# Attention's head loop on five engines: a hardware loop of ten rounds, or 32 heads written out

## The chip, the cores and the metric

The kernel runs on one core of a Trainium2 chip. The core has five engines, each with its own instruction stream: TensorE (PE; its weight loads are listed as PEld), VectorE (DVE), ScalarE (ACT), GpSimd (POOL) and SyncE (SP, which here only issues DMAs). They meet only at semaphores. The metric is the device time of one execution in microseconds.

## The reference, cut to what matters

Two transformer layers with adaptive layer norm. The first has linear attention and a mixture of eight experts, the second has softmax attention and a product-key memory. The change touches only the softmax attention of the second layer (x is 2 x 2048 x 256, 16 heads of 16 channels):

```python
scores = jnp.einsum('bqhd,bkhd->bhqk', q, k) * scale
attn = jax.nn.softmax(scores, axis=-1)
out = jnp.einsum('bhqk,bkhd->bqhd', attn, v)
```

With two batches and 16 heads there are 32 pairs, which the kernel calls heads, n = 0 to 31; each has 2048 queries and 2048 keys.

## The kernel before, in words

`build` (L2158) calls one stage after the other. `stage_attention` (L1397) is the one in question; `stage_project` makes its q, k and v ahead of it, and `stage_peer` follows it.

Within a head the exponentials of the scores are taken key tile by key tile: 16 tiles of 128 keys, in four groups of four, called quads here (j = 0 to 3). For each key tile PE makes the scores against all queries (`scores`, L1689, matmuls at L1695), ACT takes the exponential into `t_p` (`exps`, L1626, L1633), and PE weighs v with it (`weigh`, L1699: four products over query blocks, each two matmuls in the trace, so 8 matmuls at L1706 for a key tile, 32 for a quad, 128 for a head). When a head is done ACT copies the sum out of PSUM (L1658) and SP stores it (L1524).

Softmax needs a maximum for each query before the exponentials. These maxima are worked out one head ahead, between the exponentials of the head in hand: PE makes more scores (`maximum`, L1672, matmuls at L1670, and `gain_scores`, L1682), DVE reduces them (`maxima`, L1561, at L1573 and L1569), and ACT prepares `t_gain` (`gains`, L1636, L1641). In the last quad of a head DVE finishes the maxima (`whole`, L1576), PE transposes them, DVE splits them in two parts (`turned`, L1581), and SP writes them by four small DMAs (`rows`, L1499, L1504) as two further rows of `t_q`, which the next head's scores need. SP loads q and k of the head after next (`load`, L1477, 18 DMAs at L1487) and POOL copies v (L1542). So a head is worked on with up to two heads ahead of it started; `ahead` says how many there still are.

The order is written by hand in five functions named `turn(n, i, u, ahead)`, one for each engine, and `turns` (L1445) calls them. There are three slots of buffers (`SLOTS`), so `turns` makes a hardware loop (`Fori`, L1447) of ten rounds with three heads in a round; heads 30 and 31 are written out behind the loop. Inside the loop the head number n holds a register, so every wait for a semaphore's n-th value first works out that value with register instructions, which the trace lists at the line of the wait: at L1677, L1692, L1684, L1701, L1714 and L1750 on PE, at L1567, L1572, L69, L1578 and L1585 on DVE, at L1629, L1632, L1638, L1656 and L1657 on ACT; and SP works out each DMA's address at L1487 and L1524. At the end of a round each engine adds to its counter and branches back (L1447). Heads 30 and 31, and what stands ahead of the loop, have constants there. `wait_alone` (L66) puts a value into a register and waits on that, whether it is a constant or not; DVE uses it ahead of L1569.

Of the kernel before, what the change touches and what calls it, by code (L numbers as in the profile page):

```python
# [44 lines left out]
class Order:  # L45
# [15 lines left out]
    def turn(self, i, start, per):  # L61

        self.base, self.n = i * per + start, 0
# [1316 lines left out]
SLOTS = 3  # L1380
# [16 lines left out]
def stage_attention(k):  # L1397
# [3 lines left out]
    HEADS = B * H  # L1401
# [18 lines left out]
    with ExitStack() as ctx:  # L1420
# [23 lines left out]

        def turns(eng, turn):  # L1445

            with eng.Fori(0, (HEADS - 2) // SLOTS) as i:  # L1447
                for u in range(SLOTS):
                    turn(i * SLOTS + u, i, u, 2)
            for u in range(2):  # L1450
                turn(HEADS - 2 + u, (HEADS - 2) // SLOTS, u, 1 - u)

        def later(i, u, by):
            return i + (u + by) // SLOTS, (u + by) % SLOTS
# [19 lines left out]
        with nc.Block() as block:  # L1474
            @block.sync
            def _(sp):
# [32 lines left out]
                def turn(n, i, u, ahead):  # L1509
# [12 lines left out]
                    for j in range(QB):  # L1522
                        cols = bass.ds(b * S + j * 512, 512)
                        sp.dma_start(k.od_dram[:, bass.ds(hd * DH, DH), cols], o_sb[j * VW:(j + 1) * VW, :]).then_inc(o_out, 16)  # L1524

                turns(sp, turn)
                sp.wait_ge(o_out, STORED * (HEADS + 1))
                for u in range(SLOTS):
                    sp.wait_ge(qk_in[u], 16 * LOADS_PER * ((HEADS - u + SLOTS - 1) // SLOTS))

            @block.gpsimd
            def _(pool):

                for u in range(SLOTS):
                    for half in HALVES:
                        nc.gpsimd.memset(kk[half + 32:half + 64, u, :].bitcast(F32), 1.0).then_inc(ones_ready, 1)
                pool.wait_ge(ones_ready, 2 * SLOTS)
                nc.gpsimd.memset(v[:, :, :, DH:], 1.0).then_inc(v_ones, 1)

                def copy_v(n, u):  # L1540
                    b, hd = n // H, n % H
                    nc.gpsimd.tensor_copy(v[:, u, :, 0:DH], k.v[:, bass.ds(b * KT, KT), bass.ds(hd, 1), :].rearrange("p t o d -> p t (o d)")).then_inc(v_ready, 1)  # L1542

                copy_v(0, 0)
                copy_v(1, 1)

                def turn(n, i, u, ahead):
                    pool.wait_ge(pv_done, n * KT + 2)
                    if ahead >= 2:
                        copy_v(n + 2, (u + 2) % SLOTS)  # L1550

                turns(pool, turn)

            @block.vector
            def _(dve):
# [42 lines left out]
                def turn(n, i, u, ahead):  # L1598
                    for j in range(QUADS):
# [11 lines left out]
                        if there:  # L1611
                            maxima(quad, w, jm, range(3, PER_QUAD), e)

                turns(dve, turn)

                dve.wait_ge(wo_in, 16)
# [651 lines left out]
```

## Time and profile before

| | |
|---|---|
| median of 3 runs | 2849.18 us (2843.46 to 2853.5) |
| profiled execution | 2848.55 us; its span in the trace 2845.4 us |
| granted TensorE clock, mean | 0.896 |
| instructions in the trace | 44051 |
| PE, PEld busy | 2405.7, 1224.7 us |
| DVE, ACT, POOL busy | 1947.2, 1508.7, 477.5 us |

The span is one execution as the profiler saw it. The 3.15 us between the span and the profiled execution's time lie around the program. The attention loop takes from some 1100 us to 2430 us of the span. The share of busy time is over all stages, each with limits of its own, so what the change is worth has to be read in the attention's own stretch. A granted clock of 1 is 2.4 GHz, of 0.5 it is 1.2 GHz; a stretch's figure is a mean.

### The profile page before, as it was taken

Reading aid. Unit: us, or ns where it says so; the run is one execution under the profiler, and the core shown is the slowest. Engines: PE = TensorE matmul, PEld = TensorE weight load, DVE = VectorE, ACT = ScalarE, POOL = GpSimd, SP = SyncE. Lnnn points to the kernel's source line nnn. Section 1 sums busy time; section 2 is a strip of 40 time slices with the busy share of each in tenths; the row PEclk is TensorE's granted clock in tenths of the full one; section 3 lists DMA queues with packets and bytes.
Section 4 is the critical chain, followed back from the end, with each engine's and each line's share of the span. In section 5 each row is a group of like instructions: output and inputs, shape, how many; then the busy total and the mean of one; then the engine's idle time right before and its main releaser. Section 6 shows DMA issues by size and latency. Waiting matters only on the chain. (4 is left out here: it accounts for less than half of the span.)

```text
span 2845.4 us, 44051 instructions
## 1 busy us (share of the span) xinstructions
PE 2405.7 (85%) x12378; PEld 1224.7 (43%) x12379; DVE 1947.2 (68%) x4510; ACT 1508.7 (53%) x1980; POOL 477.5 (17%) x468
## 2 busy tenths in 40 slices
PE   6968699999947748999999999999999999577777
PEld 2558666666624423333333333333333333255555
DVE  4647733333348948878878887888888785488786
ACT  1113111111112215878878887888888789454442
POOL 0013121111143110000000000000000000277675
PEclk8965589999968967999989999999999999889988
DMA  5146211111133351322231321322222230276665
GB/s 171 73 126 215 77 34 44 44 44 44 45 109 132 120 128 27 59 53 39 57 59 30 59 59 31 59 59 47 43 59 47 42 59 24 87 221 205 219 206 177
DMA packets 126115, 244.25 MB, mean 86 GB/s; under 512 B 28902, under 2 KB 69350, under 8 KB 119562
## 3 DMA queue, kind: packets, MB, share of 16 engines
q1 hardware_dynamic: 88682, 147.77, 20.9%
q0 software_dynamic: 27056, 85.09, 10.2%
q10 hardware_dynamic: 10224, 9.31, 1.0%
q8 instruction: 101, 1.65, 0.3%
q14 instruction: 52, 0.43, 0.0%
HBM read 187.67 MB, written 53.37 MB: 85 GB/s over the span
## 5 line engine op out<-in xcount | busy, mean ns | idle before, releaser
L1573 DVE TENSOR_REDUCE t_peak<-t_mx_ps 128x2 f32<-128x1024 f32 (+1 forms) x896 | 936.2, 1069 | 243.5 <-PE t_mx_ps L1670 236.5
L1633 ACT ACTIVATE t_p<-t_sT_ps 128x1024 f32<-128x1024 f32 x1024 | 992.7, 1022 | 156.6 <-PE t_sT_ps L1695 156.1
L1670 PE MATMUL t_mx_ps<-t_k,t_q 48*128 48x512 f32 x1792 | 516.1, 453 | 104.1 <-DVE t_peak L1573 84.8
L1706 PE MATMUL t_pv_ps<-t_p,t_v 128*32 128x512 f32 x4096 | 564.5, 624 | 0.7 <-ACT t_p L1633 0.6
L1695 PE MATMUL t_sT_ps<-t_q,t_k 50*128 50x512 f32 x2048 | 494.8, 455 | 9.2 <-DMA t_q<-t_negT 6.2
L1670 PEld LDWEIGHTS t_mx_ps<-t_k,t_q 48*128 48x128 f32 x1792 | 226.4, 195 | 325.9 <-DVE t_peak L1573 249.7
L1695 PEld LDWEIGHTS t_sT_ps<-t_q,t_k 50*128 50x128 f32 x2048 | 204.2, 190 | 374.6 <-ACT t_p L1633 327.3
L1870 POOL DMA_INDIRECT p_Y<-in_L_table_dram,p_sl x256 | 263.3, 1028 | 240.6 <-DVE p_sl L1955 166.5
L1542 POOL COPY t_v<-v 128x256 f32 (+1 forms) x32 | 12.8, 402 | 1268.6 <-PE t_pv_ps L1706 1268.6
L2135 PE MATMUL p_out_ps<-p_Y,p_diag 128*128 128x256 f32 x512 | 146.0, 449 | 65.9 <-ACT p_diag L2062 65.9
L1641 ACT ACTIVATE t_gain<-t_sT_ps 128x1024 f32<-128x1024 f32 x128 | 131.1, 1024 | 126.9 <-PE t_sT_ps L1670 126.8
L1035 DVE TENSOR_TENSOR e_fuse<-e_u_ps,e_silu 128x512 f32<-128x512 f32 x71 | 49.1, 692 | 206.9 <-PE e_u_ps L969 206.9
L1569 DVE CUSTOM_DVE_ANT_0 t_sums<-t_mx_ps,t_gain 128x512 f32<-128x512 f32 x256 | 174.1, 680 | 0.0
L1706 PEld LDWEIGHTS t_pv_ps<-t_p,t_v 128*32 128x32 f32 x4096 | 81.5, 109 | 186.8 <-issue 174.9
L2135 PEld LDWEIGHTS p_out_ps<-p_Y,p_diag 128*128 128x128 f32 x512 | 116.1, 230 | 105.2 <-issue 45.5
L969 PE MATMUL e_g_ps<-wg,e_xT 128*128 x284 | 138.3, 610 | 0.9 <-DVE e_xT L1030 0.4
L1013 ACT COPY e_y<-e_y_ps 128x256 f32<-128x256 f32 x71 | 26.5, 374 | 205.0 <-PE e_y_ps L978 205.0
L978 PE MATMUL e_y_ps<-wd,e_fuseT 128*128 x568 | 134.3, 379 | 0.9 <-DVE e_fuseT L1039 0.9
L969 PE MATMUL e_u_ps<-wu,e_xT 128*128 x284 | 133.8, 593 | 0.0
L938 POOL DMA_INDIRECT e_x<-h_dram,e_sl x73 | 69.3, 949 | 356.6 <-DVE e_sl L1043 353.7
L2125 PE MATMUL p_sim_ps<-wsim,p_hT 128*128 128x512 f32 x256 | 119.0, 610 | 11.6 <-ACT p_hT L2046 6.8
L978 PEld LDWEIGHTS e_y_ps<-wd,e_fuseT 128*128 128x128 f32 x568 | 107.8, 190 | 45.6 <-issue 34.6
(220 smaller groups left out, 2658.7 us busy)
## 6 DMA issues: line engine op xcount, KB each, us to landing
t_q<-qk_dram SPq DMA_DIRECT2D x192, 128.0 KB, 4.2
t_k<-qk_dram SPq DMA_DIRECT2D x192, 128.0 KB, 6.0
qk_dram<-c_parts SPq DMA_DIRECT2D x32, 512.0 KB, 3.9
ys_dram<-e_y ACTq DMA_DIRECT2D x71, 128.0 KB, 1.7
od_dram<-t_o SPq DMA_DIRECT2D x128, 64.0 KB
od<-od_dram SPq DMA_DIRECT2D x16, 512.0 KB, 6.6
t_kd<-kd_dram SPq DMA_DIRECT2D x192, 32.0 KB, 5.6
x_res<-in_L_attn_x_dram SPq DMA_DIRECT2D x1, 4096.0 KB, 21.2
```

The source lines that it names most:

```text
L969: mm = nc.tensor.matmul(ps[:], XT[:, w, c, :], weight[:, bass.ds(e, 1), c, :], start=(c == 0), stop=(c == DC - 1))
L978: mm = nc.tensor.matmul(y_ps[:, 0:D], fuseT[:, c, :], k.wd[:, bass.ds(e, 1), c, :], start=(c == 0), stop=(c == FC - 1))
L1569: nc.vector.tensor_tensor_reduce(sums[:], mx_ps[:, 2, :], gain[:, jm % 2, GAINING.index(tile), :], 1.0, LOWEST, ALU.add, ALU.max, peak[:, ...
L1573: nc.vector.reduce_max(peak[:, w, at:at + count], mx_ps[:, 0:2, :] if count == 2 else mx_ps[:, 2:3, :], AX.X).then_inc(mx_read, 1)
L1633: nc.scalar.activation(probs[:, kt % 2, hf * 1024:(hf + 1) * 1024].rearrange("p (j n) -> p j n", n=512), sT_ps[:, slot], ACT.Exp).then_inc ...
L1641: nc.scalar.activation(gain[:, jm % 2], sT_ps[:, slot], ACT.Relu).then_inc(e_done, 1)
L1670: return nc.tensor.matmul(to, q[half:half + ROWS, u, m * P:(m + 1) * P], keys[half:half + ROWS, u], start=True, stop=True)
L1695: mm = nc.tensor.matmul(sT_ps[:, slot, j, :], kk[half:half + ROWS + PARTS, u, kt * P:(kt + 1) * P], q[half:half + ROWS + PARTS, u, qb * 51 ...
L1706: mm = nc.tensor.matmul(pv_ps[j * VW:(j + 1) * VW, :], v[:, u, kt, :], probs[:, kt % 2, j * 512:(j + 1) * 512], start=(kt == 0), stop=(kt ...
L1870: nc.gpsimd.indirect_dma_start(Y[:, u, j, :], None, io["L1_table"], bass.IndirectOffsetOnAxis(ap=sl[:, u, j:j + 1], axis=0)).then_inc(y_in ...
L2125: mm = nc.tensor.matmul(sim_ps[:, u % 2, n * 512:(n + 1) * 512], hT[:, c, u * P:(u + 1) * P], k.wsim[:, c, n * 512:(n + 1) * 512], start=( ...
L2135: mm = nc.tensor.matmul(out_ps[:, 0:D], diag[:, v % 2, j, :], Y[:, v, j, D:], start=(j == 0), stop=(j == PH - 1))
```

## The change

`turns` loses its hardware loop. It calls `turn` for all 32 heads in Python, so the whole is written out in each engine's instruction stream, and n, i, u and `ahead` are constants in every call: every wait's value and every DMA's address is a constant. The order of the work on each engine, the buffers, the semaphores and the values waited for are the same.

```diff
         def turns(eng, turn):
 
-            with eng.Fori(0, (HEADS - 2) // SLOTS) as i:
-                for u in range(SLOTS):
-                    turn(i * SLOTS + u, i, u, 2)
-            for u in range(2):
-                turn(HEADS - 2 + u, (HEADS - 2) // SLOTS, u, 1 - u)
+
+            for n in range(HEADS):
+                turn(n, n // SLOTS, n % SLOTS, min(2, HEADS - 1 - n))
```

## Rows read from the trace of the kernel before

**Rows 1.** Busy time by stretch, L1706 alone, one head each: length, busy (count), clock, DMA.

```profile
1101.40:1142.38 40.98, 17.83 (x128) 2.56 (x128) 0.98 0.18 25
1142.38:1182.44 40.06, 17.05 (x128) 2.52 (x128) 1.00 0.32 53
...
1268.85:1309.30 40.45, 17.05 (x128) 2.52 (x128) 1.00 0.28 52
...
1650.11:1690.88 40.77, 17.04 (x128) 2.52 (x128) 1.00 0.26 51
...
2323.80:2363.87 40.07, 17.05 (x128) 2.51 (x128) 1.00 0.30 52
```

**Rows 2.** The same view in nine stretches of three heads, and their sum.

```profile
1434.04:1566.33 132.29, 56.35 (x384) 7.81 (x384) 0.91 0.24 48
...
1818.80:1943.00 124.20, 52.01 (x384) 7.59 (x384) 0.99 0.26 51
...
sum 1141.36, PE 478.49 PEld 68.86; mean PE 53.16 PEld 7.65
```

**Rows 3.** L1447's instructions: how many, min/median/max ns, first and last start.

```profile
L1447 PEldq COMPARE_BRANCH  x10: 83/3367/3857, 1218.5 to 2359.8; - x10
...
L1447 DVEq COMPARE_BRANCH  x10: 50/56/68, 1219.4 to 2360.8; - x10
...
L1447 ACTq COMPARE_BRANCH  x10: 40/45/45, 1220.3 to 2361.7; - x10
```

**Rows 4.** Order of time, PEld, around the first branch back: start, length; idle before, releaser.

```profile
1219.04 0.16 PEld L1706 LDWEIGHTS t_pv_ps<-t_p,t_v 128*32 128x32 f32 x8 [0.37 <-issue]
1222.28 0.19 PEld L1670 LDWEIGHTS t_mx_ps<-t_k,t_q 48*128 48x128 f32 x2 [3.08 <-issue]
```

**Rows 5.** Order of time around the last branch, which isn't taken.

```profile
2360.41 0.16 PEld L1706 LDWEIGHTS t_pv_ps<-t_p,t_v 128*32 128x32 f32 x8 [0.37 <-issue]
...
2361.40 0.19 PEld L1670 LDWEIGHTS t_mx_ps<-t_k,t_q 48*128 48x128 f32 x2 [0.84 <-DVE t_peak L1573]
...
2366.02 0.16 PEld L1706 LDWEIGHTS t_pv_ps<-t_p,t_v 128*32 128x32 f32 x8 [0.37 <-issue]
```

**Rows 6.** Busy time by stretch, all engines, a quad each: PE, PEld, DVE, ACT, POOL, clock.

```profile
1212.04:1225.36 13.32, 10.91 (x67) 4.33 (x65) 9.29 (x15) 9.44 (x11) 0.40 (x1) 0.89 0.05 12
1225.36:1238.57 13.21, 12.65 (x66) 4.61 (x64) 8.33 (x12) 8.49 (x10) 0.00 (x0) 0.72 0.79 147
1238.57:1248.44 9.87, 9.32 (x66) 3.45 (x64) 8.52 (x12) 8.67 (x10) 0.00 (x0) 1.00 0.00 0
...
2353.42:2363.87 10.45, 9.74 (x67) 3.62 (x65) 9.10 (x15) 9.12 (x11) 0.00 (x0) 1.00 0.02 3
2363.87:2373.75 9.88, 9.33 (x66) 3.57 (x64) 8.53 (x12) 8.72 (x10) 0.00 (x0) 1.00 0.09 28
2373.75:2383.59 9.84, 9.29 (x66) 3.54 (x64) 8.52 (x12) 8.66 (x10) 0.00 (x0) 1.00 0.00 1
2383.59:2391.80 8.21, 8.21 (x59) 3.04 (x57) 6.83 (x10) 7.26 (x9) 0.00 (x0) 1.00 0.01 3
2391.80:2400.68 8.88, 7.78 (x51) 2.15 (x50) 1.76 (x4) 8.06 (x10) 0.00 (x0) 1.00 0.02 4
```

**Rows 7.** Register instructions of one of PE's waits, L1677.

```profile
L1677 PEldq ALU_OP  x940: 32/32/36, 1096.7 to 2359.5; - x188
```

**Rows 8.** The page's part 3: DMA packets that carry instructions, MB, share of time.

```profile
q8 instruction: 101, 1.65, 0.3%
q14 instruction: 52, 0.43, 0.0%
```

**Rows 9.** The page's part 5: groups of DVE and ACT; count, busy us, mean ns, idle.

```profile
L1573 DVE TENSOR_REDUCE t_peak<-t_mx_ps 128x2 f32<-128x1024 f32 (+1 forms) x896 | 936.2, 1069 | 243.5 <-PE t_mx_ps L1670 236.5
L1633 ACT ACTIVATE t_p<-t_sT_ps 128x1024 f32<-128x1024 f32 x1024 | 992.7, 1022 | 156.6 <-PE t_sT_ps L1695 156.1
```

**Rows 10.** Busy time by stretch, all engines, last loop round and attention's end.

```profile
2247.00:2433.00 186.00, 172.69 (x1159) 60.93 (x1151) 125.15 (x173) 162.80 (x173) 0.80 (x2) 0.99 0.16 34
```

## The prediction

> **What bounds the kernel now.** I read the attention stage as a row of equal pieces and looked for the pieces that are longer than the others. The first view gives the busy time of L1706 in stretches that begin at the first product of a head; each holds exactly 128 matmuls, so the bounds are right. A head without disturbance takes 40.06 or 40.07 us [rows 1]. Within it a quad takes 9.87 us, and the last quad, with the maxima turned and written for the next head, 10.45 us [rows 6]. In a quad of 9.87 us PE is busy 9.32, DVE 8.52 and ACT 8.67 us at a granted clock of 1.00: no engine is full, but each is near it, and they hand work round in a ring.
>
> The 27 heads 2 to 28 take 1141.36 us together [rows 2]. At 40.07 us each they would take 1081.89. So 59.47 us are lost there, and the view by three heads shows where: every stretch of three is longer than 3 x 40.07 = 120.21 us, from 124.20 (3.99 too long, clock 0.99) to 132.29 us (12.08 too long, clock 0.91) [rows 2]. There are nine such stretches, and nine branches back in the loop of ten rounds. The view of L1447 shows the branch itself. Of PE's ten branches the one that isn't taken lasts 83 ns, the median 3367 and the longest 3857 ns; DVE's last 50 to 68 and ACT's 40 to 45 ns [rows 3]. So a round's end stalls PE alone.
>
> In order of time, PE's weight loads stand idle 3.08 us with "issue" as the reason, i.e. for nothing that the profile shows, at the first branch back [rows 4]; at the last, not taken, the same place has 0.84 us, waiting for DVE [rows 5]. The quad with the branch takes 13.32 us instead of 10.45. The next one takes 13.21 instead of 9.87, and its granted clock is 0.72, where the clean ones have 1.00 [rows 6]. So TensorE idles, the chip grants it 1.2 GHz for a part of the next quad, and the ring runs slower until 2.4 GHz is back. One branch costs 2.87 us of stall and here 3.34 us of clock.
>
> **The change part by part.** *The nine branches back go.* Gain: 59.47 us, less what isn't theirs. Heads 4 and 13 have no branch in them, and take 40.45 and 40.77 us [rows 1], 0.38 + 0.70 = 1.08 us too much. I leave those in. 59.47 - 1.08 = 58.39 us, or 6.49 us a branch. It splits into stall, 9 x 2.87 = 25.8 us (the one quad as price for all), and clock, the other 32.6 us. What is late next when the stall goes is what is late in the other two heads of a round: PE waits 0.84 us for DVE. That wait is inside the 40.07 us, so it is already paid.
>
> The chip's control flow is a place to weigh a rule. The median taken branch of PE has 3367 ns [rows 3]. The Trainium skill, page "Advanced Engine Details and Errata", section "Control Flow Timing", puts a compare-and-branch at about 108 ns; by that figure nine branches cost 1.0 us and the change would give an estimated 2847.6 us. The row of 83 ns for PE, and those of DVE and ACT, agree with it; the nine taken ones on PE don't, and the measurement decides.
>
> *The register instructions go.* PE has 940 at L1677 alone, 32 ns each [rows 7], and DVE, ACT and SP have theirs. I price them at nothing, since the trace has a place where constants are already used: head 30, written out behind the loop. Its first two quads do the full work and take 9.88 and 9.84 us, against 9.87 in the loop [rows 6]. The 0.37 us of "issue" ahead of L1706 also stands both in the loop's last round and in head 30 [rows 5]. What hides these instructions is the ring: the sequencers run ahead while the engines work. If that cover were gone, 940 x 32 ns = 30 us is the least they cost. Bounds: from 0.03 us less to 0.01 more a quad, times 120 quads, -3.6 to +1.2 us.
>
> *The last quad of a head.* SP's wait for the turned maxima, its four row DMAs and PE's wait for them get constants. Head 30's last quad takes 8.88 us and its neighbour 8.21 us, both with less work, a difference of 0.67; in the loop the difference is 10.45 - 9.87 = 0.58 [rows 6]. I take 0, as the two differ in work; the bounds are 0 and 29 x 0.09 = +2.6 us.
>
> *SP's and POOL's streams.* SP's 18 loads a head lose their address work, so they go out sooner. They fill the slot of the head after next, so an earlier landing buys nothing, and nothing is moved past anything else. POOL is busy 0.40 us in a head's last quad [rows 6]. Both at 0. DVE keeps the two instructions of `wait_alone`.
>
> *New code.* All engines now run 32 heads of code never run before. I take 0. Heads 0 and 1, the loop's first round, are such code for every engine: head 1 takes 40.06 us, and head 0 40.98 us at a clock of 0.98 [rows 1]. Head 30 is also new code. The bound on the other side is a rival below.
>
> Sum: 2848.55 (profiled execution, 3.15 us over its span) - 58.4 = 2790.2 us. The median of the runs is 0.6 us above the profiled execution, so I give 2790 for the median too.
>
> **The rivals.** *Slower: the new code stalls the engines.* Today DVE, ACT, SP and POOL branch to code that is at hand [rows 3]; written out, each stretch of code has to come in by DMA once. The instruction queues carried 101 + 52 packets [rows 8] for 44051 instructions, 288 for each. DVE's 896 reductions and ACT's 1024 exponentials [rows 9], SP's 26 DMAs a head (832) and about 1000 waits, accumulator reads and the like (an estimate by the code) make 3750, or 13 packets. If each stops its engine as PE is stopped now, and PE loses its clock behind it, 13 x 6.49 = 84 us come on top: 2790 + 84 = 2874 us. It makes the kernel slower from 58.39 / 6.49 = 9 stalls on. Against it: the five heads 0 to 2, 30 and 31 should have had two of them, and heads 0, 1 and the full quads of 30 show none.
>
> The Trainium skill, page "Runtime: NRT & Kernel Launch", section "Instruction fetch mechanics", says that code in sequence is fetched ahead, mostly hidden, and that a branch beyond what is loaded stalls. The 40.06 us of head 1 [rows 1] and PE's branch [rows 3] agree.
>
> *The clock falls anyway.* If the granted clock went down as often without the stalls, only the 25.8 us of stall would go: 2823 us. The Trainium skill, page "TensorE: Matmul & The Clock Gate", section "A second HAM failure mode: psum-queue depth-cycling", has a kernel whose clock swings by small idle times alone. Here PE has such idle times in each quad (0.84 us, rows of the first key tile of head 30), yet the last round and the two heads behind it, 186 us on end, have 0.99, the rest of one dip included [rows 5, 10]. That speaks against it.
>
> *Small waits in every head's end.* Heads 4 and 13 show that a head can be 0.38 or 0.70 us late without a branch [rows 1]. If the new rhythm did 0.70 us to all 31 ends, 21.7 us come back: 2812 us.
>
> *Nothing changes.* PE's branch stall could be replaced by equal stalls in its own straight code, 2849 us. Within a round PE runs three heads of straight code, and the middle one takes 40.07 us.
>
> *Faster still.* If the register instructions are on the path against the reading of head 30, 30 us more go: 2760 us, or less.
>
> **How the numbers follow.** The forecast gets 0.80. Clock falls anyway 0.04, small waits 0.05, faster still 0.04, nothing changes 0.02, slower 0.05. The predicted time is the forecast's, 2790 us. Its own range is the sum's bounds: down 3.6 and 1.1 (if heads 4 and 13 become clean), up 1.2 and 2.6, and on either side some 5 us by which runs differ (2843.46 to 2853.5): 2780 to 2799. To hold 8 in 10 it takes in the small waits: 2779 to 2812. About 0.3% is what a measurement can tell from no change. Faster by more than that: 0.80 + 0.04 + 0.05 + 0.04 = 0.93; within it 0.02; slower 0.05.
>
> **What would show it.** In the profile after: no branch at L1447 or its successor, no "issue" of 3 us on PE's weight loads, and heads 1 to 29 at 40.07 us each; the attention's granted clock 1.00 in all slices from head 1 on; quads of 9.87 us still, since registers cost nothing; instructions down by about 6000; fewer packets on q8 (nothing is read again) and more than 52 on q14, with no idle time to go with them. It is wrong if some engine shows "issue" idle of microseconds at points spread evenly along the attention (new code), if slices of clock below 1 stay in mid-attention, or if the last quads are longer than 10.45 us. A quad well under 9.8 us would show that the register instructions weren't hidden.

## The result, and the profile after

The changed kernel takes 2780.26 us (median of 4 runs, 2775.62 to 2786.16) against 2848.22 us (4 runs); the ratio is 0.9751, 95% interval 0.9727 to 0.9774. It is faster by about 68 us, where the forecast had 58. By the ratio and the median of the prediction that is 2778 us, just below the low end of the range.

The page of the changed kernel: span and instructions, and the packets of code.

```profile
span 2784.3 us, 38616 instructions
...
q8 instruction: 74, 1.21, 0.2%
q14 instruction: 57, 0.47, 0.1%
```

5435 instructions are gone. Fewer packets come on q8 and five more on q14, as each stretch of code is now read once [rows 8]. No branch is left in the attention (L1447 has no successor).

Busy time by stretch of the changed kernel, all engines, in the columns of [rows 6]: heads 3, 12, 13 and 16 whole, then the whole attention, and the last stage up to the end of the span.

```profile
1221.82:1261.76 39.94, 37.57 (x259) 14.30 (x257) 34.71 (x48) 35.14 (x38) 0.40 (x1) 1.00 0.32 53
1581.20:1624.58 43.38, 39.92 (x259) 15.10 (x257) 34.90 (x48) 35.52 (x38) 0.40 (x1) 0.93 0.31 49
1624.58:1670.65 46.07, 42.63 (x259) 15.93 (x257) 34.51 (x48) 34.97 (x37) 0.40 (x1) 0.88 0.27 45
1751.72:1792.75 41.03, 37.56 (x259) 14.33 (x257) 34.70 (x48) 35.12 (x38) 0.40 (x1) 1.00 0.32 52
1100.94:2382.35 1281.41, 1198.43 (x8130) 451.60 (x8128) 1066.40 (x1446) 1114.85 (x1176) 11.64 (x29) 0.99 0.30 50
...
2382.35:2784.33 401.98, 298.16 (x960) 198.17 (x960) 315.20 (x1840) 183.61 (x406) 258.83 (x256) 0.87 0.66 197
```

The same two stretches of the kernel before:

```profile
1101.40:2431.29 1329.89, 1235.07 (x8130) 455.43 (x8128) 1065.63 (x1446) 1115.74 (x1176) 11.69 (x29) 0.96 0.25 48
2431.29:2845.43 414.14, 300.38 (x960) 199.55 (x960) 315.93 (x1840) 183.64 (x406) 263.29 (x256) 0.87 0.64 191
```

The profiled executions, 2848.55 and 2786.16 us, differ by 62.4 us. The attention gives 48.5 of them, and the last stage, whose lines the change doesn't touch, 12.2. In the attention, the heads 1 to 11 and 22 to 29 take 39.9 to 40.0 us, a little less than the 40.07 of before [rows 1]. Heads 12 to 21 don't.

Three quads of the changed kernel tell which parts: the last quad of head 2, where a branch stood, then the last of head 12 and the first of head 13.

```profile
1211.50:1221.82 10.32, 9.62 (x67) 3.62 (x65) 9.11 (x15) 9.08 (x11) 0.40 (x1) 1.00 0.02 5
...
1610.80:1624.58 13.78, 12.00 (x67) 4.44 (x65) 9.31 (x15) 9.49 (x11) 0.40 (x1) 0.80 0.03 7
1624.58:1639.60 15.02, 14.39 (x66) 5.19 (x64) 8.34 (x12) 8.53 (x9) 0.00 (x0) 0.62 0.82 133
```

At the place of the branch the quad fell from 13.32 [rows 6] to 10.32 us at clock 1.00. So the stall and its clock loss are gone, and a clean last quad is 0.13 us shorter than before as well. The end of head 12 looks like a branch, but none is there. What PE waited for is in the order of time of its weight loads:

```profile
1615.31 0.16 PEld L1704 LDWEIGHTS t_pv_ps<-t_p,t_v 128*32 128x32 f32 x8 [0.36 <-issue]
1618.11 0.18 PEld L1693 LDWEIGHTS t_sT_ps<-t_q,t_k 50*128 50x128 f32 x2 [2.64 <-DMA t_q<-t_negT]
```

It was the row DMAs that it waited for, 2.64 us long. That idle time, and no branch, stands ahead of the quad of 15.02 us at a mean clock of 0.62.

In the last stage the difference is on DVE. Order of time of the kernel before, shortly behind one of DVE's branches back (the reason stands in brackets):

```profile
2586.55 0.08 DVE L1928 DVE_READ_ACCUMULATOR2_ANT p_dot<- 128x1 f32 x1
2590.06 1.22 DVE L1941 TENSOR_REDUCE p_val<-p_sim_ps 128x16 f32<-128x1024 f32 x1 [3.43 <-issue]
2595.25 0.17 DVE L1961 SCALAR_TENSOR_TENSOR p_gk<-p_score,p_gelu 128x8 f32<-128x8 f32 x1 [3.97 <-issue]
```

The same place in the changed kernel:

```profile
2533.90 0.07 DVE L1926 DVE_READ_ACCUMULATOR2_ANT p_dot<- 128x1 f32 x1
2533.90 1.21 DVE L1939 TENSOR_REDUCE p_val<-p_sim_ps 128x16 f32<-128x1024 f32 x1
2535.04 0.15 DVE L1959 SCALAR_TENSOR_TENSOR p_gk<-p_score,p_gelu 128x8 f32<-128x8 f32 x1
```

Before, DVE stood still twice in a round for "issue"; after, it doesn't. The waits of DVE in the last stage of the kernel before (total us, times, longest) sum these up:

```profile
DVE p_gk L1961 <- issue: 19.5, 5, 4.0
DVE p_val L1941 <- issue: 17.1, 5, 3.6
```

The kernel before had a sign of its own that the prediction took no row of. PE's branches back in the loop over the experts (L927), whose body has 128 PE instructions, are short:

```profile
L927 PEldq COMPARE_BRANCH  x34: 76/208/212, 404.7 to 792.6; - x34
```

A taken branch of PE with a short body takes 208 ns there, against 3367 ns at L1447, whose body has 1771.

So three things were open: whether PE's branch alone made the 59 us, why the row DMAs are late in ten heads, and why an untouched stage gained.

### The profile page after: what moved, and what is told of

Read it like the earlier page. It is cut to its first block and busy times, and to the rows that moved or that the text cites. A ratio compares the mean times of both kernels' runs of the same rounds, so it can differ in the third digit from the quotient of the medians.

```text
span 2784.3 us, 38616 instructions
## 1 busy us (share of the span) xinstructions
PE 2365.4 (85%) x12378; PEld 1217.4 (44%) x12379; DVE 1947.6 (70%) x4510; ACT 1507.8 (54%) x1980; POOL 471.0 (17%) x468
## 5 line engine op out<-in xcount | busy, mean ns | idle before, releaser
L1668 PE MATMUL t_mx_ps<-t_k,t_q 48*128 48x512 f32 x1792 | 506.1, 444 | 87.1 <-DVE t_peak L1571 87.1
L1704 PE MATMUL t_pv_ps<-t_p,t_v 128*32 128x512 f32 x4096 | 549.8, 609 | 0.7 <-ACT t_p L1631 0.6
L1693 PE MATMUL t_sT_ps<-t_q,t_k 50*128 50x512 f32 x2048 | 489.0, 443 | 14.4 <-DMA t_q<-t_negT 10.0
L1540 POOL COPY t_v<-v 128x256 f32<-128x256 f32 x32 | 12.7, 400 | 1219.5 <-PE t_pv_ps L1704 1219.5
L2133 PE MATMUL p_out_ps<-p_Y,p_diag 128*128 128x256 f32 x512 | 132.4, 417 | 32.0 <-ACT p_diag L2060 31.7
L2133 PEld LDWEIGHTS p_out_ps<-p_Y,p_diag 128*128 128x128 f32 x512 | 106.7, 211 | 67.0 <-ACT p_diag L2060 40.7
```

Source lines behind the costliest of these rows:

```text
L1668: return nc.tensor.matmul(to, q[half:half + ROWS, u, m * P:(m + 1) * P], keys[half:half + ROWS, u], start=True, stop=True)
L1693: mm = nc.tensor.matmul(sT_ps[:, slot, j, :], kk[half:half + ROWS + PARTS, u, kt * P:(kt + 1) * P], q[half:half + ROWS + PARTS, u, qb * 51 ...
L1704: mm = nc.tensor.matmul(pv_ps[j * VW:(j + 1) * VW, :], v[:, u, kt, :], probs[:, kt % 2, j * 512:(j + 1) * 512], start=(kt == 0), stop=(kt ...
L2133: mm = nc.tensor.matmul(out_ps[:, 0:D], diag[:, v % 2, j, :], Y[:, v, j, D:], start=(j == 0), stop=(j == PH - 1))
```

## The experiments

The loss by the branches is explained by PE's code not being at hand (theory A). Its rivals are the register instructions, the loop ends of all engines, and a price of the branch itself. For the last stage the theory is that DVE's loop stays loaded or not by where its code lies; the rival is chance.

The runs were made in groups, and the kernel before ran in each: its medians are 2848.22 us beside the result, 2855.21 beside the first four runs below, 2851.05 beside the runs with DVE's code moved, 66 empty instructions, and packets moved, and 2851.66 beside the rest. So a difference between runs of two groups is sure to some 4 us only; ratios and the stretches of one profile are the safer guide.

### The changed kernel again

No edit.

> The changed kernel again, as the base for the others. Its first profile (2786.16 us) has the attention 49 us and the last stage 12 us shorter than before, and it holds one large disturbance, at the end of head 12 (13.78 us for the last quad, 15.02 for the next, at half clock), and last quads of 10.7 to 11.4 us in heads 13 to 21. Theory A: these come from PE's code packets, which arrive while SP's row DMAs are under way, and since the code is the same in each execution they stand at the same heads again, 12 to 21, give or take one. Theory B: they are chance, and stand elsewhere or nowhere. Last stage: 402 us again if it is a property of the program, 414 us as in the kernel before if it was chance.

2782.47 us, ratio 0.9740 (0.9711 to 0.9770). Heads 12, 13 and 22 of its profile:

```profile
1589.05:1631.78 42.73, 39.49 (x259) 15.08 (x257) 34.88 (x48) 35.51 (x38) 0.40 (x1) 0.95 0.28 50
1631.78:1675.11 43.33, 40.23 (x259) 14.85 (x257) 34.51 (x48) 34.97 (x37) 0.40 (x1) 0.93 0.29 48
1999.11:2039.00 39.89, 37.53 (x259) 14.25 (x257) 34.70 (x48) 35.12 (x38) 0.40 (x1) 1.00 0.31 53
```

The same heads, the same shape, and a last stage of 400.0 us: neither is chance. The trace has the start of every packet on q8. Set against the end of its head, in the two profiles of this kernel:

```
heads      packet starts, us before the head's end   last quad, us
5 to 11    3.1 to 4.3                                 10.33 to 10.35
12         8.9; 8.3                                   13.78; 13.11
13 to 21   7.3 to 9.2                                 10.35 to 11.42
22 to 26   10.8 to 13.5                               10.32 to 10.35
```

A late head's own end is late, so the places are clearer from the start of the last quad. In a clean head SP sends the four row DMAs 1.9 to 3.8 us into that quad, and the last one lands at 5.7. In the late heads a packet starts 2.1 to 4.8 us into it; in the clean ones at 1.2 us or before (head 20 of the second profile, 10.35 us), or at 6.0 or behind. So where a packet starts while the row DMAs are sent or on their way, they go out and land late, and the next head's scores wait. The two late heads of the kernel before that have no branch, 4 and 13 [rows 1], are the same thing: packets start 2.3 and 2.5 us into their last quads.

### Only PE written out

```diff
         def turns(eng, turn):
+            if eng is nc.tensor:
+                for n in range(HEADS):
+                    turn(n, n // SLOTS, n % SLOTS, min(2, HEADS - 1 - n))
+                return
             with eng.Fori(0, (HEADS - 2) // SLOTS) as i:
```

> Only PE's 32 heads are written out; SP, POOL, DVE and ACT keep the loop. Theory 'PE's branch': the nine stalls and the clock behind them go, 59 us, as nothing else is on the way: attention 1281 us as in the changed kernel. Theory 'registers': the register instructions on DVE and ACT cost too; then the quads stay at 9.87 us but the last quads at 10.46 us instead of 10.33, and 4 us of the gain are missing. Theory 'place of the code': DVE's stream is that of the kernel before, so the last stage takes 414 us, not 402. Together: about 2796 us in a profile like the first one of the changed kernel. If DVE's loop made no difference there: 2786.

2797.49 us, ratio 0.9803 (0.9777 to 0.9829). The last quad of head 2, and the last stage:

```profile
1212.09:1222.55 10.46, 9.75 (x67) 3.66 (x65) 9.10 (x15) 9.13 (x11) 0.40 (x1) 1.00 0.02 3
...
2379.31:2793.54 414.23, 296.92 (x960) 197.32 (x960) 316.18 (x1840) 183.62 (x406) 263.62 (x256) 0.87 0.63 191
```

The attention takes 1278.7 us, 51.2 less than before; heads 13 to 21 have the late rows here too, some 6 us in all, so the branches gave about 57. Three expectations met: the branch losses go with PE's loop alone; the last quads keep their 10.46 us, so the 0.12 us of the last quad come from constants on the other engines; and with DVE's stream as before the last stage takes 414.2 us again.

### All but PE written out

```diff
+            if eng is not nc.tensor:
+                for n in range(HEADS):
+                    turn(n, n // SLOTS, n % SLOTS, min(2, HEADS - 1 - n))
+                return
             with eng.Fori(0, (HEADS - 2) // SLOTS) as i:
```

> SP, POOL, DVE and ACT written out, PE keeps its loop of ten rounds. Theory 'PE's branch': nine stalls of 3.3 us stay, each with its clock loss, so the attention keeps 1330 us, or 1326 if the last quads gain 0.13 us by the constants on DVE and SP. Theory 'place of the code': DVE's stream is that of the changed kernel, so the last stage takes 402 us: 2833 us in all. The rival by which all five engines' loop ends matter would give half of the gain or so, 2815 us.

2834.57 us, ratio 0.9927 (0.9899 to 0.9954). The last quad of head 2, the first of head 3, and the last of head 4:

```profile
1214.39:1227.41 13.02, 10.58 (x67) 4.14 (x65) 9.31 (x15) 9.40 (x11) 0.40 (x1) 0.91 0.08 24
1227.41:1242.34 14.93, 14.31 (x66) 5.25 (x64) 8.34 (x12) 8.54 (x9) 0.00 (x0) 0.62 0.77 121
...
1302.02:1312.35 10.33, 9.64 (x67) 3.63 (x65) 9.13 (x15) 9.12 (x11) 0.40 (x1) 1.00 0.03 7
```

The mirror of the run before it: the branch loss is there, the 10.33 us too, and the last stage takes 398.4 us. The attention takes 1333.7 us, not less than the 1329.9 of before: packets meet the row DMAs in eight heads without a branch (8.5 us before the end of head 1, for one, whose last quad takes 10.87 us). What this kernel gains, it gains in a stage that the edit doesn't name. The other engines' loop ends show no cost.

### PE's code moved

```diff
             def _(pe):
+                for _ in range(133):
+                    pe.nop().then_inc(k.spare[0], 1)
                 pe.nop().then_inc(pv_done, 2)
```

> The kernel before, with its loop, and 133 empty PE instructions ahead of the attention, which do nothing but move PE's code in memory. Worked out from where the code packets fall, the 1771 instructions of PE's loop body then touch one packet of code less. Theory 'the body doesn't stay loaded': now it does, PE's branch takes 0.2 us in place of 3.4, no stall, the clock stays at 1.00, and the loop gives 55 to 59 us without being written out: 2790 us. Rival 'a loop of this size always stalls' (or the constants made the gain): branch 3.4 us again, 2849 us. What the 133 instructions cost by themselves is under 7 us and lies where PE waits for its first loads.

2871.18 us, ratio 1.0065 (1.0047 to 1.0084): slower. L1448 is the loop here.

```profile
L1448 PEldq COMPARE_BRANCH  x10: 79/3698/4776, 1229.0 to 2384.6; - x10
```

The branch is no shorter, and at its longest 4.8 us. This reckoning of what stays loaded was wrong. Theory A isn't refuted by it, but needed another trial, with a body clearly smaller (the last experiment). The empty instructions themselves cost more than expected, too:

```profile
L1667 PEldq EVENT_SEMAPHORE  x133: 51/51/51, 1029.3 to 1049.4; - x133
```

They start 0.151 us apart and take 20 us together. Most of it passes while PE waits for its loads, and the attention starts 5.5 us later (1106.94 us against 1101.40). Heads 1 to 29 take another 15 us more, with the longer branches.

### DVE's code moved, behind the attention

```diff
                 dve.wait_ge(wo_ready, B)
+                for _ in range(40):
+                    dve.nop().then_inc(k.spare[1], 1)
```

> The kernel before with its loop on all engines, and 40 empty DVE instructions (under 2 us, while DVE has nothing to do) between the attention and the last stage. They move the code of the last stage's DVE loop and change nothing else. Theory 'place of the code': that loop of 284 instructions now stays loaded as in the changed kernel, its two stalls of 3.4 to 5 us a round go, and the last stage falls from 414 to 402 us or less: 12 to 15 us faster than before, fewer packets on the 14th queue. Rival 'chance, or something else of the change': no difference, 414 us.

2838.66 us against 2851.05 for the kernel before beside it, ratio 0.9961 (0.9946 to 0.9976): 12.4 us faster by 40 instructions that do nothing. The last stage, and the packets:

```profile
2433.09:2833.64 400.55, 291.83 (x960) 194.11 (x960) 315.14 (x1840) 183.61 (x406) 256.96 (x256) 0.89 0.65 197
```

```profile
q14 instruction: 27, 0.22, 0.0%
```

27 packets in place of 52 [rows 8]: DVE's loop there is no longer read again in each round, and the "issue" waits at both lines are gone. That is the last stage's gain, isolated.

### Half as many branches

```diff
-            with eng.Fori(0, (HEADS - 2) // SLOTS) as i:
-                for u in range(SLOTS):
-                    turn(i * SLOTS + u, i, u, 2)
+            with eng.Fori(0, (HEADS - 2) // (2 * SLOTS)) as i2:
+                for m in range(2 * SLOTS):
+                    turn(i2 * (2 * SLOTS) + m, i2 * 2 + m // SLOTS, m % SLOTS, 2)
```

> The kernel before, with six heads in a round of the loop and five rounds in place of ten: four branches back are taken, not nine. Theory 'price by the branch': PE's four branches of 3.4 us cost 4 x 6.49 = 26 us, so 32 us of the 58 are gained, 1298 us of attention; constants give nothing, the waits still use registers. DVE's and ACT's bodies also double, to 579 and 572 instructions; if these no longer stay loaded, as DVE's loop in the last stage didn't, their branches stall too, beside PE's: then the quads behind the branches are several us longer, up to 4 x 5 us on top. The last stage takes 400 or 414 us by the place of its code; DVE's stream is moved by 288 instructions, which by the reckoning for the earlier run keeps it loaded: 400.

2801.61 us, ratio 0.9837 (0.9799 to 0.9875). The last quad of head 5 and the first of head 6, and the attention:

```profile
1334.25:1346.89 12.64, 9.75 (x67) 3.79 (x65) 9.11 (x15) 9.14 (x11) 0.40 (x1) 1.00 0.06 15
1346.89:1358.33 11.44, 10.89 (x66) 3.98 (x64) 8.53 (x12) 8.71 (x10) 0.00 (x0) 0.85 0.68 121
1101.84:2394.82 1292.98, 1205.58 (x8130) 445.76 (x8128) 1066.06 (x1446) 1114.77 (x1176) 11.62 (x29) 0.99 0.27 50
```

Five branches fewer gave 36.9 us in the attention, against 32 expected. Registers and loop are still there. The last stage takes 405.2 us, between the 400 expected and the 414 of before; why is open. DVE's and ACT's branches took no longer in spite of their doubled bodies, so that fear was wrong; q14 carried 106 packets, read without a stall that shows.

### A stall without a branch

In the changed kernel, at the end of heads 2, 5, ... 26; with 66, 22 and 11 instructions:

```diff
                         weigh(n, u, ahead, 4 * j + 3)
+                        if last and n % SLOTS == 2 and n < 27:
+                            for _ in range(66):
+                                pe.nop().then_inc(k.spare[0], 1)
```

> The changed kernel, with 66 empty PE instructions at the end of heads 2, 5, ... 26, where the branches back stood; by the 5.6 us that 133 of them took ahead of the attention they hold PE's sequencer for 2.8 us, a little less than a branch's 3.3. Theory 'a stall of the sequencer, whatever its reason, costs itself and then the clock': each costs some 2.3 us and lets the clock fall for the next quad, 4 to 6 us in all, so 36 to 55 us come back of the 68. Rival 'what costs is the loading of code itself or the registers': 9 x 2.3 = 21 us or less, and the clock stays at 1.00.

2887.34 us, ratio 1.0131 (1.0114 to 1.0148): 105 us over the changed kernel's 2782.47, twice what was expected. The expectation took 5.6 us for 133 empty instructions, but that was only the later start of the attention; they took 20 us. At 0.151 us each, as there, the 66 held the sequencer for 10 us.

```profile
1228.77 0.32 PEld L1669 LDWEIGHTS t_mx_ps<-t_k,t_q 48*128 48x128 f32 x2 [9.28 <-issue]
```

> The changed kernel with 22 empty PE instructions where each of the nine branches back stood. In the run with 66 they came 0.151 us apart, so this holds the sequencer for 3.3 us, as a branch did (median 3.37 us). No branch, no code loaded again, no registers. Theory 'a stall of the sequencer, whatever its reason': last quads of 12.5 to 13.3 us there and clock losses behind them as before, 50 to 60 us slower than the changed kernel, 2835 us. Rival 'code loading itself costs more than the stall': 9 x 2.2 = 20 us or less, clock at 1.00.

2805.20 us, ratio 0.9833 (0.9801 to 0.9865). The last quad of head 2, the first of head 3, and PE's idle time between them:

```profile
1211.82:1223.76 11.94, 9.65 (x67) 3.78 (x65) 9.14 (x15) 9.17 (x11) 0.40 (x1) 1.00 0.04 10
1223.76:1235.11 11.35, 10.79 (x66) 4.05 (x64) 8.50 (x12) 8.66 (x10) 0.00 (x0) 0.85 0.90 151
```

```profile
1221.23 0.22 PEld L1669 LDWEIGHTS t_mx_ps<-t_k,t_q 48*128 48x128 f32 x2 [2.39 <-issue]
```

> The same with 11 empty instructions, 1.7 us at each of the nine places. By the stall the last quads are 0.8 to 1.2 us longer: 9 us. If the clock falls behind these shorter stalls too, another 10 to 33 us. Theory 'the clock only falls behind a long idle of PE': 2790 us, no slice below 1.00. Rival 'any idle at this place does it': 2800 to 2820 us.

2776.99 us, ratio 0.9732 (0.9700 to 0.9764). The same two quads:

```profile
1213.56:1223.89 10.33, 9.64 (x67) 3.63 (x65) 9.11 (x15) 9.10 (x11) 0.40 (x1) 1.00 0.03 5
1223.89:1233.77 9.88, 9.32 (x66) 3.55 (x64) 8.53 (x12) 8.67 (x10) 0.00 (x0) 1.00 0.79 146
```

The three together: a sequencer held for 1.6 us costs nothing, as PE's weight loads stand idle for the same 0.84 us, waiting for DVE, as without it. Held for 3.3 us, it idles PE for 2.39 us, stretches the quad by 1.6 us, and brings the clock loss of the next quad, without any branch or register. But of the nine places only six had one in the clock's record, and 23 us came back, not the 50 to 60 expected. The trace tells the nine apart. At the six the weight loads stood idle for 2.36 to 2.43 us; at the other three, behind heads 8, 11 and 26, for 2.05 to 2.07, as here behind head 8, where the wait for DVE ended last:

```profile
1469.19 0.22 PEld L1669 LDWEIGHTS t_mx_ps<-t_k,t_q 48*128 48x128 f32 x2 [2.05 <-DVE t_peak L1568]
```

The branch idles PE longer (3.08 us in [rows 4], 2.85 to 3.45 over the nine) and had its clock loss at all nine. So the kind of the cost is shown, and its size by 22 instructions isn't the branch's. With 66 instructions, idle times of 8.8 to 9.3 us, the clock fell at all nine places again.

### The packets moved away from the row DMAs

The changed kernel with the lines of PE's move above and 95 in place of 133:

> The changed kernel with 95 empty PE instructions ahead of the attention (4 us, where PE waits for loads). A head has 519 PE instructions and a packet of code 256, so the packets move by 7 instructions from head to head; 95 more should bring the meeting of code packets and row DMAs from heads 12 to 21 to heads 0 to 8, with its costly first head ahead of head 0. Theory 'they meet': the long last quads now stand in heads 0 to 8, and none in 12 to 21; 5 to 9 us faster than the changed kernel. Rival 'a property of those heads': still at 12 to 21, 0 to 4 us slower.

2773.93 us, ratio 0.9727 (0.9709 to 0.9744). Heads 1, 7 and 12, and the attention:

```profile
1143.79:1184.69 40.90, 37.52 (x259) 14.24 (x257) 34.70 (x48) 35.12 (x38) 0.40 (x1) 1.00 0.31 52
1387.11:1428.06 40.95, 37.57 (x259) 14.28 (x257) 34.70 (x48) 35.12 (x38) 0.40 (x1) 1.00 0.30 51
1587.75:1627.68 39.93, 37.55 (x259) 14.33 (x257) 34.70 (x48) 35.11 (x38) 0.40 (x1) 1.00 0.31 53
1101.65:2374.04 1272.39, 1191.78 (x8130) 449.98 (x8128) 1066.25 (x1446) 1114.22 (x1176) 11.62 (x29) 1.00 0.29 50
```

The late heads moved to 0 to 7, as worked out beforehand, and the costly pair is gone. The attention's 1272.4 us against 1281.4 and 1282.4 show the gain; the ratio's interval overlaps with the changed kernel's. Then with every head's PE code brought to 640 instructions:

```diff
             def _(pe):
+                for _ in range(73):
+                    pe.nop().then_inc(k.spare[0], 1)
...
+                def spread(kt):
+                    for _ in range(8 if kt < 9 else 7):
+                        pe.nop().then_inc(k.spare[0], 1)
...
                         weigh(n, u, ahead, 4 * j)
+                        spread(4 * j)
```

and so behind the other three products of a quad.

> The changed kernel with 121 empty PE instructions spread over each head (7 or 8 behind each key tile's product), so that a head has 640 = 2.5 x 256 of them, and 73 ahead of the attention. Then the code packets come at the same two places in every other head, chosen clear of the row DMAs. Theory 'they meet': every last quad is 10.33 us, the attention some 11 us shorter than in the changed kernel, 2770 us. It also doubles what the change removed: by the register theory 7.5 empty instructions a key tile at 42 ns would show (16 x 0.3 = 5 us a head, 150 us); by the forecast's reading the ring hides them and the quads stay at 9.87 us.

2772.46 us, ratio 0.9723 (0.9707 to 0.9739). Head 16, its third and last quad, and the attention:

```profile
1741.60:1781.51 39.91, 37.55 (x259) 14.30 (x257) 34.71 (x48) 35.13 (x38) 0.40 (x1) 1.00 0.31 53
1761.31:1771.18 9.87, 9.29 (x66) 3.58 (x64) 8.52 (x13) 8.66 (x10) 0.00 (x0) 1.00 0.01 2
1771.18:1781.51 10.33, 9.65 (x67) 3.63 (x65) 9.13 (x15) 9.11 (x11) 0.40 (x1) 1.00 0.02 5
1099.49:2367.91 1268.42, 1193.45 (x8130) 450.45 (x8128) 1066.26 (x1446) 1115.13 (x1176) 11.60 (x29) 1.00 0.29 50
```

All of heads 1 to 29 take 39.9 to 40.0 us. 30 more PE instructions a quad leave it at 9.87 us. They start 0.151 us apart too, not 0.042, so the 121 of a head take the sequencer some 18 us of its 40, and still don't show. This kernel has the lowest median of all, some 8 to 10 us under the changed one's 2780.26 and 2782.47; the intervals of their ratios overlap, the attention's 1268.4 against 1281.4 and 1282.4 us is the clearer sign. From the run before it, it can't be told apart.

### A loop whose body is shorter

```diff
-                    for j in range(QB):
+                    for j in range(QB if kt in (0, KT - 1) else 1):
```

> The kernel before with a PE loop body of 1267 instructions in place of 1771: of the four products of a key tile with v only the first is made, save for the first and last key tile, so this part of the result is left out. Theory 'a body stays loaded up to some size between 1267 and 1771': PE's branch takes 0.2 us. Theory 'the limit lies lower, near the last stage's 258': 3.4 us again, and then the loop could only be kept by a body a fifth as long. The heads get shorter if PE was what bound them; if the ring of the other two engines does, they stay near 39 us.

L1447 of this kernel, its q8, and 1000 us of its attention:

```profile
L1447 PEldq COMPARE_BRANCH  x10: 76/208/218, 1218.9 to 2297.3; - x10
```

```profile
q8 instruction: 17, 0.28, 0.0%
```

```profile
1240.00:2240.00 1000.00, 940.24 (x4333) 344.46 (x4332) 868.78 (x1179) 878.99 (x927) 10.02 (x25) 1.00 0.28 52
```

The loop, the nine taken branches and all register waits are there. The branch takes 208 ns, q8 carries 17 packets in place of 101, and the clock stays at 1.00. So a taken branch by itself costs PE 0.2 us, and the 3.4 us are the reading again of a body of 1771 instructions; one of 1267 isn't read again. PE has less to do in this kernel, and it leaves out part of the result, so its heads and its single time, 2781.29 us, are no measure of what such a loop would gain. The Trainium skill, page "Runtime: NRT & Kernel Launch", section "Instruction fetch mechanics", says that a taken branch to code outside the loaded window waits for that code to be fetched; this pair of runs agrees. With the sizes there it doesn't agree: the section gives PE room for 2048 instructions, and puts the window at two pages, of 256 instructions each; the body of 1771 was read again all the same, and the one of 1267 wasn't. The measurement decides.

## Why the prediction was right or wrong

**The nine branches (58.4 us).** The step and its size held. Attention sum: 59.5 us for branches (heads 4 and 13 included), then the 0.13 us a head (3.6), less what heads 12 to 21 lost in the profile (3.4 + 6.1 for heads 12 and 13, 5.3 for the other eight: 14.9) gives 48.2; measured 48.5. The cause is shown: PE alone written out takes the loss away, the others alone don't, a stall without a branch brings a quad's delay and the clock loss, and a loop that stays loaded has neither. The split, 25.8 us of stall and 32.6 of clock, holds only roughly. The nine quads with a branch are 23.9 us longer than 10.45 us in all, and the quads behind them some 33.5 longer than 9.87; but the clock is already at 0.87 to 0.98 in the former, so their 23.9 us aren't stall alone.

**The register instructions (0).** Right for all quads but a head's last. The others take 9.87 us before and after, 30 more instructions a quad don't show, and the looped short body runs at clock 1.00. The Trainium skill's 108 ns for a compare-and-branch (page "Advanced Engine Details and Errata", section "Control Flow Timing") fits no engine closely: the short body's taken branch takes 208 ns on PE, about twice that, one not taken 76 to 83, and those of DVE and ACT 40 to 68, about half [rows 3]. So the prediction was too generous when it said that these rows agree; the 3367 ns were the reading of code.

**The last quad (0, bounds 0 to +2.6).** Wrong in sign, small. I excluded a gain here because head 30's difference, 0.67, was no smaller than 0.58. The quad went from 10.45 to 10.33 us, 29 times: -3.6 us. The run with PE alone written out keeps 10.46 us, so the constants that count are those on the other engines. SP sends the first row DMA of a clean head 1.93 us into the last quad in the changed kernel and 2.03 before, so 0.10 of the 0.12 us are gained ahead of it. That this is the chain of maxima and turn on DVE, in which nothing hides a register instruction, is my reading; no run takes DVE's or ACT's alone.

**New code (0).** No engine stalls on reading it, as heads 0 and 1 had shown; the rival of 2874 us is refuted. But I put its cost at nothing where its packets meet other DMAs: in ten heads the row DMAs landed late, 14.9 us in one profile and some 11 in the other. That the meeting in time is the cause is shown by the heads that moved with the packets; how a packet holds up the row DMAs, no run takes apart. The rival of small waits had this in kind, from heads 4 and 13, which are the same meeting, though not its place. The expectation that heads 1 to 29 would all take 40.07 us failed.

**What was missing: the failed step.** No step of the sum looked beyond the attention, so all that follows it stood in the sum at nothing, without a reason. Writing out the loop moves the code of all that follows it, and DVE's loop in the last stage, which had been read again each round, stays loaded now: -12.2 us in the profile, and -12.4 us measured by itself. Its "issue" waits of 3.4 and 4.0 us were in the trace before; the prediction took no row of that stage. With this term and the last quads the sum would have been 2790 - 12 - 4 = 2774 us, and with the 11 to 15 us of the late rows 2785 to 2789; the profiled execution, by which the sum is made, took 2786.16. So that 2790 lies only 4 us above it is in good part luck: two gains that the sum hadn't, 16 us, and a loss that it hadn't, 15 us, nearly cancel. In the median they don't, as the profiled execution was the slowest of its four, 6 us over their median, where that of before lay beside its median. Whether the other three had smaller losses by late rows is open, as they have no trace. The range's low end, 2779 us, held a spread of 5 us and small gains in the attention, and nothing for another stage, and so was 1 us too high.

**The clock falls anyway.** Refuted: with the stalls gone the changed kernel's attention has one dip from head 1 on, behind head 12's late rows, and the kernels with its packets moved have none (attention's clock 1.00 in the rows above).

## What to carry over

When idle time is put down to "issue" just behind a branch back, count the loop body's instructions and see whether the code packets grow with the rounds: shorten the body until it stays loaded, or write it out, and look for the same in every loop of the program, since moving code can cure or cause it elsewhere. In this kernel a stall that idled PE for 2.4 us or more was paid twice, by itself and by a quad behind it with a part at 1.2 GHz, while one that left the usual 0.84 us cost nothing. Where a chain of short DMAs is on the critical path, a packet of code that arrives in its midst makes it late; some empty instructions ahead of the loop can move the packets away.

## What the runs showed of the hardware that I had not expected

- 40 empty DVE instructions made the kernel 12.4 us faster (0.9961), by nothing but where the code lies. 133 on PE made it 16 us slower (1.0065), of which some 5.5 us are the instructions' own time.
- PE kept a loop body of 1267 instructions and not one of 1771; moving the longer one by 133 didn't help. DVE's body of 284 was read again or not by its place, while its bodies of 291 and 579 in the attention showed no stall.
- A packet of code of 16 KB (1.65 MB in 101 packets) holds up 8 KB row DMAs by up to 1.6 us at heads 12 to 21: they landed 3.5 us after issue at most in the changed kernel, 1.9 in the median.
- An empty PE instruction took 0.151 us, ahead of the attention as well as behind queued matmuls. 11 of them behind a head cost nothing, nor did 121 spread over a head.
- Behind idle times of PE's weight loads of 2.36 to 2.43 us the granted clock fell at six places of six, behind 2.05 to 2.07 us at none of three, and behind 2.85 us and more at all nine branches of the kernel before.
